# Cross-attention and routed LoRA layer: products of probabilities and values issued at the end of a unit, and a new order of the first weights, loads and fills

## The edit

In the units, PV moves from ahead of `turn` and the second slot to behind them, just ahead of the shifted scores. On DVE `out_norm` moves to the end of the unit, behind the emptying of the second slot and the layer norms. In the front, the four extra fills (biases, gate and LoRA transposes) join the list of fills; PE makes the k weights, then bq, c0, c1, then the q weights, k0 to k3, x0, x1, then the v weights, and q0 and q1 last. c is loaded ahead of the q weights and x ahead of the v weights. DVE does the layer norm of group 0 between the low parts of the k and of the q weights, and its half of the Wo permutation after the v weights. GpSimd (POOL) rounds k of group 0 before its half of the Wo permutation and q after it.

```diff
+    FIRST_NAMES = ("bq", "c0", "c1", "k0", "k1", "k2", "k3", "x0", "x1", "ag", "bv", "q0", "bt", "q1")
...
@@ sync
-            sp.wait_ge(w_loaded["q"], 16)
-            sp.dma_start(x_sb[:], x_t[0]).then_inc(x_loaded, 16)
-            sp.wait_ge(w_loaded["v"], 16)
-            sp.dma_start(c_sb[:], c_t[0]).then_inc(c_loaded, 16)
+            sp.wait_ge(x_loaded, 16)
...
@@ gpsimd
-            permute_wo(pool, nc.gpsimd, 1).then_inc(wo_permuted, 1)
-            pool.wait_ge(weight_done, 3 * KC)
-            nc.gpsimd.memset(v_blk[:], 0.0).then_inc(tiles_zeroed, 1)
...
+            pool.wait_ge(mask_made, 3)
+            before_rounds(QK[2:], round_k)
+            pool.wait_ge(row_loaded, 16 * 3)
+            make_xbo(0, 0)
+            permute_wo(pool, nc.gpsimd, 1).then_inc(wo_permuted, 1)
+            before_rounds(QK[:2], round_q)
+            pool.wait_ge(weight_done, 3 * KC)
+            nc.gpsimd.memset(v_blk[:], 0.0).then_inc(tiles_zeroed, 1)
...
@@ scalar
                 if n == "q":
                     act.wait_ge(inter_loaded, 16 * (HB + 1))
+                    act.dma_start(c_sb[:], c_t[0]).then_inc(c_loaded, 16)
+                elif n == "v":
+                    act.dma_start(x_sb[:], x_t[0]).then_inc(x_loaded, 16)
                 act.dma_start(raw[n], w.rearrange("(c p) n -> p c n", p=P)).then_inc(w_loaded[n], 16)
...
+            weight_his(0, "k")
             for name in BEFORE.names:
+                if name == "k0":
+                    weight_his(1, "q")
...
+                elif name == "ag":
+                    weight_his(2, "v")
...
@@ vector
+            weight_los(0, "k")
+            do_fill(BEFORE, "c0")
+            do_fill(BEFORE, "c1")
+            dve.wait_ge(x_loaded, 16)
+            layer_norm(0, 0, x_sb, xn)
+            weight_los(1, "q")
+            do_fill(BEFORE, "x0")
+            do_fill(BEFORE, "x1")
+            do_fill(BEFORE, "bv")
+            weight_los(2, "v")
+            permute_wo(dve, nc.vector, 0).then_inc(wo_permuted, 1)
...
                     last.then_inc(shift_done, 1)
-                    if not (isinstance(g, int) and g == 0 and u == 0):
-                        out_norm(g * UG + u)
...
                     if urgent:
                         norms(it, u)
+                    if not (isinstance(g, int) and g == 0 and u == 0):
+                        out_norm(g * UG + u)
...
@@ tensor
+            weights(0, "k")
             for name in BEFORE.names:
+                if name == "k0":
+                    weights(1, "q")
+                elif name == "ag":
+                    weights(2, "v")
                 do_fill(BEFORE, name)
...
                     for name in it.slots[0][u]:
                         do_fill(it, name)
+                    pe.wait_ge(max_done, g * UG + (u + 1))
+                    tr(turn[:, 0:P], top[:].rearrange("p r n -> p (r n)"), ident[:]).then_inc(max_turned, 1)
+                    for name in it.slots[1][u]:
+                        do_fill(it, name)
...
                         probs_v(g * UG + u, pu % 2, pu // 2)
-
-                    pe.wait_ge(max_done, g * UG + (u + 1))
-                    tr(turn[:, 0:P], top[:].rearrange("p r n -> p (r n)"), ident[:]).then_inc(max_turned, 1)
-                    for name in it.slots[1][u]:
-                        do_fill(it, name)
                     pe.wait_ge(shift_done, g * UG + (u + 1))
```

More of the change, by code:

```diff
@@ L59, in xattn_ffn @@
     assert (S, HB, M, H * DK * M, NG % 2, TT) == (64, 4, 4, DM, 0, 2) and RANKS[-1] == NR
-    WEIGHT_FILLS = 4
+    FIRST_NAMES = ("bq", "c0", "c1", "k0", "k1", "k2", "k3", "x0", "x1", "ag", "bv", "q0", "bt", "q1")
     PREP = ("c0", "c1", "x0", "x1", "k0", "k1", "k2", "k3", "q0", "q1")
@@ L85, in xattn_ffn @@
     SPLIT = ("c0", "c1", "x0", "x1", "h0", "h1", "H0") + LATE
-    WEIGHT_SPLITS = 3 * KC
     STEP, STEP_SPLITS = len(ORDER), 6
-    FIRST = WEIGHT_FILLS + len(PREP)
+    FIRST = len(FIRST_NAMES)
     SECOND = FIRST + len(OWN + PREP + LATE)
-    assert WEIGHT_FILLS % 2 == 0
     def first_fill(g):
@@ L122, in split @@
             if self is BEFORE:
-                before = WEIGHT_SPLITS
-            elif isinstance(self.g, int) and self.g == 0:
-                before = WEIGHT_SPLITS + 4
+                before = 0
+            elif self is ZERO:
+                before = 4
             elif self is AFTER:
-                before = WEIGHT_SPLITS + 8 + len(LATE) + (NG - 2) * STEP_SPLITS + 3
+                before = 8 + len(LATE) + (NG - 2) * STEP_SPLITS + 3
             else:
-                before = (self.g - 1) * STEP_SPLITS + (WEIGHT_SPLITS + 8 + len(LATE))
+                before = (self.g - 1) * STEP_SPLITS + (8 + len(LATE))
             return before + ([n for n in self.names if n in SPLIT].index(name) + 1)
@@ L140, in half @@
             return (self.g - 1) * (STEP // 2) + SECOND // 2
-    BEFORE = Iteration(-1, 1, True, False, WEIGHT_FILLS, ((PREP,), ((),)))
+    BEFORE = Iteration(-1, 1, True, False, 0, ((FIRST_NAMES,), ((),)))
     ZERO = Iteration(0, 0, True, False, FIRST, ZERO_SLOTS)
@@ L288, in xattn_ffn @@
         bank_drained = [sem(f"bank_drained{i}") for i in range(2)]
+        weight_hi = sem("weight_hi")
         weight_done = sem("weight_done")
@@ L356, in _ @@
                              allow_slow_non_contiguous=True).then_inc(bias_loaded, 16)
+            sp.wait_ge(c_loaded, 16)
             sp.dma_start(ag_raw[0:NR, :], la).then_inc(ag_loaded, 16)
@@ L428, in round_qk, with before_rounds @@
                 round_q(b, par)
-            permute_wo(pool, nc.gpsimd, 1).then_inc(wo_permuted, 1)
-            pool.wait_ge(weight_done, 3 * KC)
-            nc.gpsimd.memset(v_blk[:], 0.0).then_inc(tiles_zeroed, 1)
[L433 to L437, removed]
+            def before_rounds(fills, step):
                 for bank, count in BEFORE.last_drained(fills):
@@ L457, in iteration @@
                 if it.prep:
+                    if it is ZERO:
+                        pool.wait_ge(wo_permuted, 2)
                     pool.wait_ge(x_loaded, (g + 2) * 16)
@@ L521, in do_fill, with weight_his @@
                     evac(it, name, lambda bank: nc.scalar.activation(xaT[:], bank[:, 0:P], ACT.Copy))
[L524 to L528, removed]
+            def weight_his(w, name):
                 for c in range(KC):
@@ L534, in _ @@
                         nc.scalar.activation(dst[0], src[0], ACT.Copy)
-                        nc.scalar.activation(dst[1], src[1], ACT.Copy).then_inc(hi_made, 1)
+                        nc.scalar.activation(dst[1], src[1], ACT.Copy).then_inc(weight_hi, 1)
                     else:
[L537 to L541, removed]
-            for name in BEFORE.names:
-                do_fill(BEFORE, name)
+                        nc.scalar.activation(wT[name][0][:, c, :], attention_bank(n % 4), ACT.Copy).then_inc(weight_hi, 1)
+            weight_his(0, "k")
+            for name in BEFORE.names:
+                if name == "k0":
+                    weight_his(1, "q")
+                    act.wait_ge(bank_drained[BEFORE.bank("bq")], BEFORE.drained("bq"))
+                elif name == "ag":
+                    weight_his(2, "v")
+                if name == "bq":
+                    evac(BEFORE, name, lambda b: nc.scalar.activation(
+                        bqk[:], b[:, 0:2 * KC].rearrange("p (c w) -> p w c", w=2), ACT.Copy))
+                elif name == "ag":
+                    evac(BEFORE, name, lambda b: nc.scalar.activation(
+                        agT[:], b[:, 0:KC * NA].rearrange("p (c n) -> p c n", c=KC), ACT.Copy))
+                elif name == "bt":
+                    evac(BEFORE, name, lambda b: nc.scalar.activation(bT[:], b, ACT.Copy))
+                else:
+                    do_fill(BEFORE, name)
             def turn_out(u1, half, b):
@@ L685, in lo_part, with weight_los @@
                 return nc.vector.tensor_tensor(dst, src, part, ALU.subtract)
-            for w, name in enumerate("kqv"):
-                if name == "v":
-                    permute_wo(dve, nc.vector, 0).then_inc(wo_permuted, 1)
+            def weight_los(w, name):
                 for c in range(KC):
                     n = w * KC + c
-                    dve.wait_ge(hi_made, n + 1)
+                    dve.wait_ge(weight_hi, n + 1)
                     if name == "v":
@@ L700, in _ @@
                     last.then_inc(weight_drained, 1)
[L701 to L715, removed]
             def mask_qk(b, par):
@@ L771, in do_fill @@
             def do_fill(it, name):
-                if name[0] in "kq" or name == "xt":
+                if name[0] in "kq" or name in ("xt", "bq", "ag", "bt"):
                     return
@@ L786, in do_fill @@
                 dve.wait_ge(fill_done, it.done(name))
-                if name[0] == "v":
+                if name == "bv":
+                    dst, src = v_order(bv_row[:], fill[:, bank, :])
+                    nc.vector.tensor_copy(dst[0], src[0])
```

(43 more changed lines are left out.)

## The computation

```python
# x, ctx: (32, 64, 512); H = 16 heads, 4 channels M, DK = 8; interfere mixes the 4 channels of a head
qh, kh, vh = (interfere(proj(...)) for q = layernorm(x), k = ctx, v = ctx)
scores  = einsum('bhqdm,bhkdm->bhqkm', qh, kh) / sqrt(dk)
weights = softmax(scores, axis=3)                       # over k, for each channel
out     = einsum('bhqkm,bhkdm->bhqdm', weights, vh)
x = x + out.reshape(b, s, dm) @ Wo.T + bo
h = layernorm(x)
# the best of 4 ranks r (8, 16, 32, 64) is picked for each token by softmax(h @ gate_w.T + gate_b)
x = x + h @ W.T + b + (h @ A[:r].T @ B[:, :r].T) * routing_weight
```

## Where the time went without the edit

| what | before |
|---|---|
| time, median of 3 | 588.72 us (588.4 to 590.27) |
| the profiled execution's own time, and its span | 590.97 us, span 589.2 us |
| PE busy | 515.5 us (87%) |
| DVE busy | 438.5 us (74%) |
| ACT busy | 230.3 us (39%) |
| granted PE clock, mean | 0.959 |
| chain that ended last | PE 62%, DVE 25%, ACT 6%, DMA 3% |

### One profiled run, no edit

How to read it: one execution, slowest core, us unless ns; L and a number is a source line. 1 busy time by engine, 2 the same in 40 slices (tenths; PEclk the granted TensorE clock), 3 DMA queues, 4 the chain that set the end, 5 groups by cost and what they waited for, 6 DMA issues and landing times.

```text
span 589.2 us, 16061 instructions
## 1 busy us (share of the span) xinstructions
PE 515.5 (87%) x7010; PEld 442.9 (75%) x7010; DVE 438.5 (74%) x1068; ACT 230.3 (39%) x478; POOL 141.4 (24%) x115
## 2 busy tenths in 40 slices
PE   3767978899998999899989999999989999868856
PEld 3756767777887798778877788779877888757746
DVE  4853675888877787878987797778777886687752
ACT  2512245445532454335613553246332563433210
POOL 0414310307030421115030703042110603050010
PEclk9959898999999999999999999999989999998997
DMA  6920002002000100102000200110010000000000
GB/s 209 283 72 1 2 1 73 2 2 72 2 3 37 44 31 3 38 1 73 1 3 37 73 3 2 38 54 21 3 37 1 2 2 27 13 1 2 2 37 36
DMA packets 12637, 19.78 MB, mean 34 GB/s; under 512 B 3540, under 2 KB 3540, under 8 KB 12568
## 3 DMA queue, kind: packets, MB, share of 16 engines
q1 hardware_dynamic: 9928, 13.52, 7.1%
q10 hardware_dynamic: 2640, 5.24, 2.7%
HBM read 14.57 MB, written 4.19 MB: 32 GB/s over the span
## 4 chain that ended last, share of the span: by engine, by line
PE 62%; DVE 25%; ACT 6%; DMA 3%; issue 2%; POOL 0%; SPq 0%; ACTq 0%; DVEq 0%; POOLq 0%
PE fill L977 37%; PE s_exp L1138 7%; PE o_ps L1079 4%; PE o_ps L1086 3%; DVE top L878 3%; PE s_exp L1135 3%; DVE v_blk L734 3%; DVE half_vr L625 3%; ACT prob L583 2%; DVE rden L824 2%; DMA hT_xbo<-in_L_xattn_Wo_dram 2%; PE turn L1117 2%; PE fill L988 2%; DVE half_vr L627 2%; DVE st L606 2%
## 5 line engine op out<-in xcount | busy, mean ns | idle before, releaser
L583 ACT ACTIVATE prob<-s_exp 128x1024 f32<-128x1024 f32 x64 | 65.8, 1029 | 197.0 <-PE s_exp L1138 197.0
L417 POOL TENSOR_TENSOR k_top<-qk,chan_mask 128x1024 fp32r<-128x1024 f32 x32 | 61.1, 1909 | 205.8 <-ACT qk L500 166.0
L878 DVE TENSOR_REDUCE top<-s_max 128x16 f32<-128x1024 f32 x64 | 77.8, 1216 | 15.8 <-PE s_max L1101 15.4
L1138 PE MATMUL s_exp<-qk_masked 64*128 64x128 f32 x1024 | 73.6, 280 | 0.0
L455 POOL TENSOR_TENSOR x_y<-x_y,bf_row 128x512 f32<-128x512 f32 x16 | 20.1, 1281 | 199.5 <-DVE x_y L794 199.5
L1138 PEld LDWEIGHTS s_exp<-qk_masked 64*128 64x128 f32 x1024 | 64.2, 189 | 0.0
L824 DVE RECIPROCAL rden<-o_ps 128x128 f32<-128x128 f32 x64 | 61.2, 957 | 3.7 <-PE o_ps L1086 1.7
L500 ACT ACTIVATE qk<-fill,bqk 128x256 f32<-128x256 f32 x64 | 28.5, 471 | 70.1 <-PE fill L977 70.1
L554 ACT ACTIVATE qk_masked<-qk,chan_mask 128x256 f32<-128x256 f32 x124 | 55.6, 500 | 0.0
L1079 PE MATMUL o_ps<-prob,ones 128*32 128x128 f32 x1024 | 41.7, 281 | 5.1 <-ACT prob L583 3.8
L977 PE MATMUL fill<-cT_hi,wT_k_hi 128*128 128x256 f32 x128 | 40.1, 313 | 1.9 <-DVE cT_lo L685 1.9
(11 more groups left out here) (173 smaller groups left out, 1281.5 us busy)
## 6 DMA issues: line engine op xcount, KB each, us to landing
x_in<-in_x_dram SPq DMA_DIRECT2D x8, 512.0 KB, 4.1
c_in<-in_ctx_dram SPq DMA_DIRECT2D x8, 512.0 KB, 3.6
out_dram<-x_y SPq DMA_DIRECT2D x7, 512.0 KB, 2.8
qk<-in_L_xattn_Wk_dram ACTq DMA_DIRECT2D x1, 1024.0 KB, 5.5
qk_masked<-in_L_xattn_Wq_dram ACTq DMA_DIRECT2D x1, 1024.0 KB, 6.3
v_blk<-in_L_xattn_Wv_dram ACTq DMA_DIRECT2D x1, 1024.0 KB, 9.0
hT_xbo<-in_L_xattn_Wo_dram ACTq DMA_DIRECT2D x1, 1024.0 KB, 12.9
x_y<-in_L_ffn_W_dram ACTq DMA_DIRECT2D x1, 1024.0 KB, 15.6
```

Of the source, the lines that this page charges most:

```text
L417: nc.gpsimd.tensor_tensor(k_top[b % 2][:], k_sb[par][:, :, toks].unsqueeze(2).broadcast_to([P, KC, M, S]), chan_mask[:].unsqueeze(1).unsqu ...
L583: nc.scalar.activation(prob[:].rearrange("p a b c n -> p (a b c n)"), s_exp[:].rearrange("p a b c n -> p (a b c n)"), ACT.Exp, scale=SCALE)\
L878: nc.vector.tensor_reduce(top[:, :, 0:2 * M], s_max[:].rearrange("p r k m s -> p r (k m) s"), AX.X, ALU.max)\
L1138: last = mm(s_exp[:, r, kbl, mp, :], k_chan[b % 2][rows, kb, 2 * mp:2 * mp + 2].rearrange("p m s -> p (m s)"), q_par[b % 2][rows, kb].rear ...
```

## Measured

The edit cost 4.6% of the run time.

The changed kernel takes 616.56 us (median of 4 runs, 613.99 to 619.62), against 588.56 us for the kernel before, run beside it: 28.0 us more, ratio 1.0464 with a 95% interval of 1.0431 to 1.0496. The profiled execution has a span of 617.8 us (before 589.2).

What follows compares the result with a forecast made beforehand. The prediction took PE, busy 87% of the span, to bound the kernel in the units. Its terms, +25 + 4 - 6 - 9 = +14 us, gave 603 us; likeliest 599 us, range 583 to 609.

Steps and rivals of the forecast that it cites:

- Direction: Whole kernel: chances given as slower 0.66, faster 0.27, within 0.3% 0.07.
- Size of the middle groups: Six middle groups: four waits of PE open or grow, 4.2 us for each group, 25 us in all.
- fill o1: Unit 1: without PV in between, PE idles about 1.0 us more while DVE's four copies empty v1's bank.
- fill x1: Unit 2: the existing wait for cT_lo, hanging on the exponential ahead of it, grows by 1.0 us.
- From unit 4 to unit 5: After unit 4: `turn` waits about 1.0 us for `top`, as `out_norm` now stands behind the norms in DVE's queue.
- From unit 6 to unit 7: After unit 6: `turn` waits about 1.2 us for `top`, with `out_norm` ahead of it in DVE's full queue.
- what the units give back, 6 us: Units: the wait for the exponentials, 3.8 us, and some 2 us of waits for the shift go.
- 4 us for the last group: Last group: four units have an empty first slot, where PV alone covered `top`; 4 us lost.
- Front: Start of the kernel: first scores come near 47 us instead of 55.8, 9 us earlier.
- The sum was shaded without a row: Total: 603 us lowered to a likeliest 599, since some new idle time in the units would overlap the old.
- The way to 580 us: DVE's early second-slot copies take up two of four waits; units lose 6 us against 6 gained, front's 9 us stand.

## Afterwards

### Why the kernel became slower, and where the prediction went wrong

The main cause: putting the products of probabilities and values (PV) at the end of a unit, with the division of their result behind DVE's norms, costs 38.7 us. The kernel with these two moves alone took 628.35 us against 589.66. The new front alone (weights, loads and first fills in the new order) took 578.74 us and gave 10.9 us back. PE does no less work after the moves. PV, 1.0 us, had stood where PE otherwise waits for a copy or a maximum, and now it stands where PE would have been busy anyway.

**Direction: right. Size of the middle groups: right, in part by luck.** The prediction said that each of the six middle groups (second to seventh of eight) gets 4.2 us more of idle time, 25 us in all. Two of them became 4.2 us longer, the others 2.8 to 5.7 us, 26.3 us in all. But only 16.9 us of that is new idle time of PE. The other 9.3 us are matmuls that took longer, mostly at a lower granted clock (0.95 to 0.97 in all six groups, against 1.00 in five of them before), and the sum had no such term.

**The places in a middle group: two right, one nearly, one wrong.** It named four waits. A fill waits until the fill two places ahead of it has been copied out of its bank.
- At fill o1 (a product with Wo in unit 1, which needs the bank of v1), 1.0 us was forecast and 1.27 measured, from nothing.
- At fill x1 (a transpose in unit 2, which needs the bank of c1), 1.0 us was forecast; the wait grew by 0.65 us, with 0.3 at the transpose of the maxima (`turn`) just ahead.
- From unit 4 to unit 5, 1.0 us was forecast; `turn` waits 1.43 us instead of 0.27, and fill h1 (a transpose in unit 4) 0.36. The path is longer than foreseen: ScalarE idles 0.99 us until the divided result is there to be copied, and brings the masks and copies that stand behind that copy late. The Trainium skill, page "TensorE: Matmul & The Clock Gate", section "Architectural detail: the array is 16× 32×32, not 1× 128×128", calls the queues of ScalarE and VectorE strictly first-in, first-out. The trace agrees: the masks ran only behind the copy.
- From unit 6 to unit 7, 1.2 us more was forecast, and the wait of `turn` fell from 1.73 to 0.34 us. The division is on DVE's path there, as foreseen, for 1.2 us. But GpSimd's rounding of k now starts 1.1 us later behind the last copy of fill f1 (2.6 instead of 1.5 us), since PV now stands ahead of the scores that it waits for, and by then the steps of DVE's layer norm are over. Before, two of these steps, 0.16 us each when undisturbed, took 1.84 and 0.96 us, and ended as GpSimd's multiplications of 1.89 and 1.04 us ended. After, all steps in this group take 0.16 to 0.17 us, and the reciprocal that now meets the rounding of k takes its usual 0.95 us. The Trainium skill, page "SBUF — State Buffer", section "SBUF: two separate sides", has DVE and GpSimd share a pair of ports under an exclusive lock, which a DVE operation with two SBUF inputs needs against a GpSimd one that reads SBUF. The trace agrees: the steps of two SBUF inputs stood still, and the reciprocal, which reads PSUM, did not.

What filled the gap of that last term in the sum are two costs that were not in it: fill f0 (an FFN product in unit 6) waits 0.81 us for ScalarE's late copy of k3, and the clock.

**The clock: not in the sum.** In the fifth of the eight groups PE's matmuls take 1.5 us longer. After `turn`'s wait of 1.43 us the granted clock is 0.58 over the next 2.7 us, so mostly at the 1.2 GHz level, and 12 matmuls take 2.40 instead of 1.41 us; in the kernel before that group ran at 1.00 throughout. Over the kernel, PE is busy 13.2 us longer for the same 7010 matmuls: of the 28.6 us between the two spans this is nearly half. The Trainium skill, page "TensorE: Matmul & The Clock Gate", section "What's actually happening", gives two levels of the clock, set by how busy PE has been lately. The trace agrees with both, 0.58 right behind a wait, against 1.00 in that group before, where PE idled 3.7 us instead of 6.3.

**Step that failed: what the units give back, 6 us, and group 0 at nothing.** The prediction took the waits for the exponential, 3.8 us, and some 2 us for the shift off the sum. The first do vanish, and the second fall from 2.7 to 0.8 us. But they lay in the first of the eight groups (group 0) and in the last (of the 3.8 us, 1.2 and 2.6), and these two groups, with the end of the kernel, became 6.8 and 7.0 us longer all told, not shorter: in each of them `turn` alone waits 7.0 us instead of 0.8 and none. The prediction had 4 us for the last group and nothing for group 0, though `turn` was left there with short or empty first slots too. So for these two groups it had 4 - 6 = -2 us, and they took 13.8 us more. With both moves undone and the front kept, group 0 took 61.6 us instead of 70.3, so its loss is that of the moves and not of the front. Where a wait vanishes because the work ahead of it was taken away, the work has to be done elsewhere, and the credit is not a saving.

**Front: right, a little small.** 9 us were forecast, by first scores at 47 us; they began at 43.4, the first maxima came 11.5 us earlier, and the front alone gave 10.9 us.

**The sum was shaded without a row.** The terms gave 603 us; the forecast was lowered to 599 and its range ended at 609, on the ground that new idle time would overlap the old. The one place whose wait came out smaller than before, `turn` of unit 7, is no such overlap, and more came on top. By the terms as measured (front -11.5, middle groups +26.3, group 0 +6.8, last group and end +7.0) it is +28.6 us. The way to 580 us that the prediction named, with DVE's earlier copies taking up two of the four waits, did not open: the units lost 38.7 us with these copies early.

**What the runs showed beyond it.** PV covers more than the prediction's two copies, o1 and x1: a place between `turn` and the second slot keeps the cover of these two and is no good either. With only PV and `turn` exchanged, the kernel took 610.03 us instead of 578.74: the interval from the last fill of a unit to the next `turn` is fixed by DVE (6.36 us in that kernel, 6.37 before), and PV had left it. Ahead of `turn` PV lies in both kinds of interval; every other place leaves one. With PV between `turn` and the second slot and the division late, the kernel took 635.49 us, more than the changed kernel's 616.56: there PV no longer holds GpSimd's rounding back, and DVE's two steps are stalled again. The division is tied to PV's place. With PV early and the division late the kernel took 615.56 us, since PV waited 25.9 us for the division to read its banks. With PV late and the division early it took 672.24 us, since DVE stood waiting for PV. How the 38.7 us divide between the two moves can't be said: neither was made alone without a wait of its own. A division behind the copies of the second slot but ahead of the norms was not run. How much the clock alone costs was not isolated by a run either; the 13.2 us are read from the traces.

### What to carry to other kernels

A group of instructions without urgency on the engine that bounds the kernel is filler: before moving it, list the intervals that other engines fix (end of a fill to its bank, end of a fill to the next maximum) and ask in which of them it stands now and in which it will. If an interval has the same length in both traces (3.70 and 3.70 us, 6.36 and 6.37 us), what left it is paid in full. New waits can also be paid in clock. A front that runs ahead of the steady state can be kept on its own: here 578.7 us, the fastest of the kernels run.

### What was not expected of the hardware

- Waits of PE of 1.8 us and less, a few in a group of 68 us, were enough here for a stretch at the low clock level: the fifth group was granted 0.97 with 6.3 us of idle time and 1.00 with 3.7 us. The clock fell there behind a wait of 1.43 us, not behind those of 1.27 and 1.83 us ahead of it. It isn't the total that decides: with the division alone moved, the fifth group (66.2 us, 6.0 us of idle time) was granted 1.00 and the groups beside it, with the same idle time, 0.97; in the kernel before, one of five groups with 3.7 us was granted 0.97.
- A small DVE step can cost as much as a large GpSimd operation: 0.16 us became 1.84 us beside a GpSimd multiplication of 1.89 us, and whether it does depends on shifts of about 1 us between engines.
